# Deformable convolution at the end of a four-layer kernel: gathers and last products half by half of the positions

## What was changed

The gathers and VectorE's work on them run through all nine taps of tiles 0 to 3 first, and then through all nine taps of tiles 4 to 7. The products of each half have 128 columns and a bank of their own; ReLU, the products with w3, residual, last ReLU and store are made once per half. The first half's residual stands after the first part of the second half on VectorE, and its products with w3 after the second half's first tap on TensorE. Both stores are on the queue of SyncE.

```diff
-        parts = [(k, a, b) for k in range(TAPS) for a, b in (((0, 4), (4, 8)) if k < TAPS - 1 else ((0, 4), (4, 6), (6, 8)))]
+        parts = [(k, 0, 4) for k in range(TAPS)] + [(k, 4, 8) for k in range(TAPS - 1)] + [(TAPS - 1, 4, 6), (TAPS - 1, 6, 8)]
...
-        def res_rows(a):
-            return res[:].rearrange("p (t a o) -> p a t o", t=T, a=4)[:, a]
+        def res_rows(h, a):
+            return half_of(res, h).rearrange("p (t a o) -> p a t o", t=HT, a=4)[:, a]
...
-            sp.wait_ge(S["ob"], 4)
-            sp.dma_start(half_of(out, 0), half_of(res, 0)).then_inc(S["stored"], 16)
+            for h in range(2):
+                sp.wait_ge(S["ob"], 4 * h + 4)
+                sp.dma_start(half_of(out, h), half_of(res, h)).then_inc(S["stored"], 16)
...
-            for k in range(TAPS):
-                pe.wait_ge(S["flip"], 2 * k + 2 + (k == TAPS - 1))
-                mm(bank(2)[:, 0:T * CB], w2d[:, k, :], flipped[k], start=k == 0, stop=k == TAPS - 1).then_inc(S["conv_ps"], 1)
-
-            pe.wait_ge(S["quads_a"], 2)
-            pe.wait_ge(S["quads_v"], 1)
-            pe.wait_ge(S["h3"], 1)
-            for a in range(4):
-                r = slice(32 * a, 32 * a + 32)
-                mm(bank(4 + a)[:, 0:T * CB], w("w3T")[r, :], h3[r, :], start=True, stop=True).then_inc(S["w3_ps"], 1)
+            def gathered_taps(h):
+                for k in range(TAPS):
+                    last = h == 1 and k == TAPS - 1
+                    pe.wait_ge(S["flip"], TAPS * h + k + 1 + last)
+                    m = mm(bank(2 + h)[:, 0:HT * CB], w2d[:, k, :], flipped[k][:, HT * CB * h:HT * CB * (h + 1)],
+                           start=k == 0, stop=k == TAPS - 1)
+                    if h == 1 and k == 0:
+                        third(0)
+                m.then_inc(S["conv_ps"], 1)
+
+
+            def third(h):
+                pe.wait_ge(S["h3"], h + 1)
+                if h == 0:
+                    pe.wait_ge(S["quads_a"], 2)
+                    pe.wait_ge(S["quads_v"], 1)
+                else:
+                    pe.wait_ge(S["o"], 4)
+                for a in range(4):
+                    r = slice(32 * a, 32 * a + 32)
+                    mm(bank(4 + a)[:, 0:HT * CB], w("w3T")[r, :], h3[r, HT * CB * h:HT * CB * (h + 1)], start=True, stop=True)\
+                        .then_inc(S["w3_ps"], 1)
+
+            gathered_taps(0)
+            gathered_taps(1)
+            third(1)
...
-            act.wait_ge(S["conv_ps"], TAPS)
-            a_(h3, bank(2)[:, 0:T * CB], ACT.Relu, scale=bns[:, 1:2], bias=bnb[:, 1:2]).then_inc(S["h3"], 1)
-            for a in range(4):
-                act.wait_ge(S["o"], a + 1)
-                a_(res_rows(a), res_rows(a), ACT.Relu, bias=bnb[:, 2:3]).then_inc(S["ob"], 1)
-            act.wait_ge(S["ob"], 4)
-            act.dma_start(half_of(out, 1), half_of(res, 1)).then_inc(S["stored"], 16)
+            for h in range(2):
+                act.wait_ge(S["conv_ps"], h + 1)
+                a_(h3[:, HT * CB * h:HT * CB * (h + 1)], bank(2 + h)[:, 0:HT * CB], ACT.Relu, scale=bns[:, 1:2], bias=bnb[:, 1:2])\
+                    .then_inc(S["h3"], 1)
+                for a in range(4):
+                    act.wait_ge(S["o"], 4 * h + a + 1)
+                    a_(res_rows(h, a), res_rows(h, a), ACT.Relu, bias=bnb[:, 2:3]).then_inc(S["ob"], 1)
...
+            def residual(h):
+                dve.wait_ge(S["res"], 2)
+                for a in range(4):
+                    dve.wait_ge(S["w3_ps"], 4 * h + a + 1)
+                    v.scalar_tensor_tensor(res_rows(h, a), bank(4 + a)[:, 0:HT * CB].rearrange("p (t o) -> p t o", o=CB), bns[:, 2:3],
+                                           res_rows(h, a), ALU.mult, ALU.add).then_inc(S["o"], 1)
+
             for n, (k, a, b) in enumerate(parts):
+                if n == TAPS + 1:
+                    residual(0)
...
-            dve.wait_ge(S["res"], 2)
-            for a in range(4):
-                dve.wait_ge(S["w3_ps"], a + 1)
-                v.scalar_tensor_tensor(res_rows(a), bank(4 + a)[:, 0:T * CB].rearrange("p (t o) -> p t o", o=CB), bns[:, 2:3], res_rows(a),
-                                       ALU.mult, ALU.add).then_inc(S["o"], 1)
+            residual(1)
```

## The program it belongs to

```python
h = relu(bn(conv1x1(x, w1)))                      # 128 -> 32 channels
off = conv2d(h, woff, 3x3, pad 1) + boff          # 27 channels
o = off[:, :18].reshape(B, 9, 2, H, W)
mask = sigmoid(off[:, 18:])
y = o[:, :, 0] + base_y                           # a place for each of nine taps
x_ = o[:, :, 1] + base_x
samp = bilinear(h, y, x_) * mask[:, None]         # four neighbours, gathered and weighted
h = einsum('bckhw,ock->bohw', samp, w2) + dcn_b   # sum over channels and nine taps
h = relu(bn(h))
out = relu(bn(conv1x1(h, w3)) + x)                # 32 -> 128 channels, residual
```

## Baseline

| what | value |
|---|---|
| time, median of three runs | 251.12 us |
| span of the profiled execution, slowest core (5) | 247.4 us |
| spans of the eight cores in it | 237.9 to 247.4 us |
| GpSimd: 72 gathers, issue | 68.8 us busy, mean 956 ns |
| TensorE busy | 130.9 us (53%) |
| VectorE busy | 107.1 us (43%) |
| ScalarE busy | 55.3 us (22%) |
| first and last gather issued, core 5 | 143.10 and 230.13 us |
| stores issued, core 5 | 244.19 and 244.20 us, 256 KB each |
| stores issued, core 4 (span 246.3 us) | 243.03 us |

### Its profile

How to read it: one execution, slowest core, us unless ns; L and a number is a source line. 1 busy time by engine, 2 the same in 40 slices (tenths; PEclk the granted TensorE clock), 3 DMA queues, 4 the chain that set the end, 5 groups by cost and what they waited for, 6 DMA issues and landing times.

```text
span 247.4 us, 1640 instructions; the slowest of 8 cores (237.9 to 247.4 us)
## 1 busy us (share of the span) xinstructions
PE 130.9 (53%) x527; PEld 84.4 (34%) x527; DVE 107.1 (43%) x257; ACT 55.3 (22%) x112; POOL 82.8 (33%) x100
## 2 busy tenths in 40 slices
PE   0699599999997988896696800110101101101030
PEld 0697477777633624374463500000000000000010
DVE  0673760421688720244679543432343234224420
ACT  2574400211663556134106300000000000000021
POOL 9100000000000000025004067777777777777300
PEclk9999979999998587779979965555555555555555
DMA  7910000000000000000000311112121211112102
GB/s 207 272 45 3 0 1 0 0 3 1 0 0 0 0 3 0 0 0 0 0 0 0 98 33 53 59 54 54 53 52 50 58 55 53 53 53 53 32 0 85
DMA packets 4488, 9.18 MB, mean 37 GB/s; under 512 B 1280, under 2 KB 2432, under 8 KB 4352
## 3 DMA queue, kind: packets, MB, share of 16 engines
q0 software_dynamic: 2304, 4.72, 6.7%
q10 hardware_dynamic: 576, 2.39, 3.1%
q1 hardware_dynamic: 1600, 1.97, 2.7%
HBM read 7.96 MB, written 1.11 MB: 37 GB/s over the span
## 4 chain that ended last, share of the span: by engine, by line
PE 41%; POOL 17%; DVE 16%; issue 15%; DMA 5%; ACT 4%; DVEq 1%; another core or an unknown queue 0%; SPq 0%; ACTq 0%
POOL G L283 17%; PE psum L365 11%; PE psum L293 4%; PE psum L392 4%; PE psum L444 2%; PE psum L436 2%; DMA wa<-in_first 2%; DVE G L1013 2%; PE psum L403 2%; PE psum L299 2%; PE psum L415 2%; DVE work L912 2%; DMA quad_table<-work 1%; PE psum L494 1%; PE psum L457 1%
## 5 line engine op out<-in xcount | busy, mean ns | idle before, releaser
L283 POOL DMA_INDIRECT G<-quad_table,ix x72 | 68.8, 956 | 28.6 <-issue 19.2
L558 PE MATMUL psum<-E,w2d 128*128 128x256 f32 x16 | 9.7, 711 | 74.1 <-issue 48.9
L1013 DVE TENSOR_TENSOR G<-G,wq 128x512 f32<-128x512 f32 (+1 forms) x19 | 12.6, 664 | 55.1 <-DMA G<-quad_table,ix 52.1
L259 POOL TENSOR_TENSOR work<-x 128x256 f32<-128x256 f32 x2 | 1.4, 724 | 102.6 <-DVE x L879 102.6
L558 PEld LDWEIGHTS psum<-E,w2d 128*128 128x128 f32 x16 | 4.0, 311 | 79.3 <-issue 51.9
L365 PE MATMUL psum<-attn,c 128*128 128x512 f32 x108 | 28.3, 425 | 3.1 <-ACT c L613 2.7
L365 PEld LDWEIGHTS psum<-attn,c 128*128 128x128 f32 x108 | 21.5, 201 | 9.3 <-issue 3.4
L712 ACT ACTIVATE kvt<-psum,bnb,bns 128x256 f32<-128x256 f32 x1 | 0.6, 566 | 94.8 <-PE psum L558 94.8
L494 PE MATMUL psum<-xs,identr 128*128 128x512 f32 x46 | 14.9, 470 | 0.0
L494 PEld LDWEIGHTS psum<-xs,identr 128*128 128x128 f32 x46 | 9.9, 220 | 3.1 <-issue 1.0
L846 DVE TENSOR_REDUCE mx<-psum 128x1 f32<-128x1024 f32 x8 | 9.5, 1219 | 2.6 <-PE psum L415 2.6
(11 more groups left out here) (219 smaller groups left out, 235.9 us busy)
## 6 DMA issues: line engine op xcount, KB each, us to landing
G<-quad_table,ix POOLq DMA_INDIRECT x72
wt<-in_rest ACTq DMA_DIRECT2D x1, 1120.0 KB, 12.4
G<-in_convs SPq DMA_DIRECT2D x1, 576.0 KB, 11.5
G<-in_convs ACTq DMA_DIRECT2D x1, 576.0 KB, 13.3
quad_table<-work SPq DMA_DIRECT2D x1, 576.0 KB, 3.7
xin<-in_x SPq DMA_DIRECT2D x1, 512.0 KB, 5.5
wa<-in_first ACTq DMA_DIRECT2D x1, 385.0 KB, 5.7
out_x<-res SPq DMA_DIRECT2D x1, 256.0 KB
```

The lines of the kernel that those rows point to most:

```text
L283: pool.indirect_dma_start(G[:, k, t, :], None, table, bass.IndirectOffsetOnAxis(ap=ix[:, TAPS * t + k:TAPS * t + k + 1], axis=0)).then_inc ...
L558: mm(bank(2)[:, 0:T * CB], w2d[:, k, :], flipped[k], start=k == 0, stop=k == TAPS - 1).then_inc(S["conv_ps"], 1)
L1013: v.tensor_tensor(four, four, wq[:, a:b, k, :].unsqueeze(3).to_broadcast([128, b - a, 4, CB]), ALU.mult).then_inc(S["gw"], 1)
```

## Expected

The prediction took the changed stretch to be bound by GpSimd's descriptor work for 72 gathers, some 88 us, unchanged. From 251.1 us it took 1.8 us for the tail and 0.4 us for the store: 248.9 us, range 247.7 to 250.2.

## Measured

Run time went up by 2.2%.

The changed kernel takes 256.85 us (median of four runs, 255.96 to 258.0) against 251.0 us: 1.022 times the time before, interval 1.016 to 1.027. The forecast was 248.9 us. Some executions of every kernel are slow ones, with one die at a lower granted clock, and a median can include them.

What follows compares the result with a forecast made beforehand.

Steps and rivals of the forecast that it cites:

- The gather stream sets the pace, whatever its order: Gather stream: GpSimd's descriptor work for 72 gathers, 68.8 us busy plus 19.2 us of gaps, takes as long as before.
- The tail is 1.8 us shorter: Behind the last gather, first product to the stores' issue: half the columns per instruction, 3.7 us instead of 5.5.
- The store saves 0.4 us: Final store: 256 KB instead of 512 KB saves 0.4 of roughly 3.2 us, since most of it is fixed.
- the sum: Whole kernel: 251.1 us less 1.8 us for the tail and 0.4 us for the store gives 248.9 us.
- 0.25 us of handovers in the tail: Tail behind the last gather: handovers between instructions were put at 0.25 us within the 3.7 us estimated for it.
- four more would make 252.9 us: Slowest core: four added handover steps of about a microsecond turn the gain into a loss, at about 252.9 us.
- the slower side: Whole kernel: the outcome of being slower by over 0.5%, given a chance of 0.04.
- New work in TensorE's idle time costs nothing: Middle of the gather stream: the first half's products, residual and store, new there, fit in the idle times.

## Looking back

### Why the prediction was wrong

**The main cause.** The forecast was 248.9 us and the kernel takes 256.85 us, because on the four cores of one die the semaphore updates (by which one instruction releases another) arrive late in the tail, the chain behind the last gather, and the change makes them later. On core 1 the waits between the same instructions add up to 12.3 us more than on core 4 (20.24 us from the last gather's issue to the last store's, against 7.96 us); in the kernel before the worst core had 4.6 us of it. The largest single step is the ReLU that starts 5.0 us after the product it waits for. In the two profiles the worst core's tail grew by 6.2 us (14.06 to 20.24), its store got 0.8 us shorter, and that makes 5.4 of the 5.9 us lost.

Two parts of the change are each enough to make the updates later. Splitting the products, 18 of 128 columns in the gather stream for 9 of 256, took 255.3 us with the old order and the old tail, 4.8 us more than the kernel before. The new order of the gathers alone took 253.6 us, 3.0 us more. The two together, with the old tail, took 255.5 us, so they do not add up. Instructions alone, without any split or new order, are also enough: eight products that nobody reads, added in TensorE's idle time to the kernel before, took 255.7 us, and with 24 the shortest executions took 257.7 and 258.4 us. But the number of products is not the whole cause in the changed kernel, as it still took 255.6 us with 14 of its 18 left out.

**The gather stream sets the pace, whatever its order: right for GpSimd.** Its 72 gathers were 69.6 us busy with 19.2 us of issue gaps, against 68.8 and 19.2 us. But the order is not free: alone it cost 3.0 us, in the tail and not in the stream.

**The tail is 1.8 us shorter: 1.6 us on the cores without late updates.** On core 4 it went from 5.52 to 3.94 us, 1.6 us less: the last product 0.80 us (estimate 0.75), the ReLU 0.46 (0.40), the four products up to the first residual piece 0.90 (0.8), the last ReLU chain 1.28 (1.2). All estimates were a little low, as half the columns took more than half the time (product 1.22 to 0.80 us, ReLU 0.56 to 0.46 us). The Trainium skill's page Perfetto Trace Analysis, section Optimizing Scalar/DVE Operations, states a data-access overhead for each instruction of ScalarE and VectorE that depends on the engine and the memory; the ReLU's 0.46 us for half the columns, against 0.56 us for all, agrees in kind.

**The store saves 0.4 us: mis-sized, 0.7 us.** From the store's issue to the end of the span core 4 went from 3.25 to 2.59 us. Together with the tail that is 2.2 us, as in the sum, because two small errors cancel. The sum was right for a core that does not end last.

**The step that failed: 0.25 us of handovers in the tail, on every core.** The number was read on core 4, while core 5, the slowest, had a wait of 0.98 us before its last transpose. The prediction took that wait for chance, of which four more would make 252.9 us, and gave the slower side 4 in 100. It is no chance: in every profile the updates were late on two to four cores of one die. That was die 1 in the profile of the kernel before and die 0 in all others, and in 27 of the 28 executions of the kernel before that were timed beside the other kernels the slowest core was on die 0. The row on core 5 was the one to build on, as the time is that of the slowest core, and there the handovers took 12.3 us more than on a clean core after the change and 4.6 us more before it.

**New work in TensorE's idle time costs nothing: wrong.** In the stream itself it costs next to nothing; the products fit in the idle time, and even a residual piece that came 4.7 us late in the middle was made good within three parts. The cost comes later, in the tail, as late updates.

**What was tried and is not the main cause.** With the first half's last stage and its store put back to the end, and the order and split kept, the kernel still took 255.5 us, so 4.3 of the 5.9 us are there without that stage; with the store alone put back it took 255.7 us; with a semaphore update for every tap 256.0 us. A lower TensorE clock is not it: it is 0.732 on die 0 and 0.740 on die 1, and the instructions of the tail take the same time on both.

**What stays open.** Why the updates are late is not shown. The changed kernel with 14 of its 18 products left out still took 255.6 us: the update of the last tap's product was in time there, and others, mostly VectorE's own, were late instead. The kernel before with two products in place of nine took 250.7 us, no less than with nine, so there is a floor of about 4 us on the worst core. All this fits a backlog shared by the engines of a core, which drains at its own pace after the stream and holds back whichever handover comes next; then a shorter tail only waits longer. The pace can be seen on core 1, where the recorded updates from 234.35 to 249.64 us are 0.73 us apart or a multiple of it; that there is a backlog is an argument from this and from the tails, and not shown.

The backlog may belong to the recording. The executions timed for the nine experiments and for the changed kernel all have the spans of their cores recorded too, so no run here shows whether the kernel is as late, or the added products cost anything, when nothing is recorded. The traces bear on it in two ways. On the late cores the profile lacks records of semaphore updates from the start of the gathers on: it kept 1,014 on core 1 and 2,081 on core 4, and of the 1,067 missing ones all but 55 are landings of DMAs. But cores 4 and 6 of the kernel before lack as many (1,083 and 1,099 kept) and had a clean tail of 9.5 us, so missing records alone do not make a late tail. The Trainium skill's page NOTIFIC — the notification-queue block, section 7.1 Overflow: three behaviours, one of which stalls the engine, says that the block which writes an engine's event records holds back inside rather than lose a record, and that this can throttle an engine. By that rule the recorded events themselves could be the backlog. Why it is one die stays open as well.

### What to carry to other kernels

Where the slowest core sets the time, read the tail's handovers on that core, and compare the same instruction over all cores: equal durations with unequal waits of 1 to 5 us between them are late updates, and no arithmetic on durations sees them. Beside a long stream of small indirect DMAs, do not take an idle engine's instructions as free before they are timed: making 18 products of 9 cost 4.8 us, more than twice the 2.2 us that halving the tail gained. Whether that cost remains when nothing is recorded is open, and taking products away gave nothing back in the kernel before (250.7 us with two). Before splitting a product to finish half of the work early, try the split alone, as it can undo the gain by itself.

### What the runs showed of the hardware that was not expected

- An engine's wait for its own preceding instruction, 0.03 us in the clean case, was 1.13 to 1.16 us again and again on core 1, and 3.09 us once; a wait for a product was up to 9.95 us. On core 1 the late updates were recorded 0.73 us apart or a multiple of it.
- The even and the odd cores of the late die differ: cores 0 and 2 of the changed kernel needed 14.99 and 14.04 us from the last gather to the store, cores 1 and 3 needed 20.24 and 18.78 us. In the kernel before, the odd cores 5 and 7 of the late die needed 14.06 and 11.75 us, and the even ones 9.5 us.
- The lateness spares what had been updated long ago. VectorE's wait for a gather that had landed passed at once on core 1, and the one behind it waited 3.09 us. GpSimd kept its pace (967 ns for a gather against 956 ns).
- A product of 128 columns took 0.80 us where one of 256 columns took 1.22 us.
